# Decoder layer on 8 cores: self-attention order on TensorE rewritten, keys rounded by ScalarE instead of VectorE

**Trace summary.** One profiled execution on the slowest core, in us unless ns is written; L12 is line 12 of the kernel. 1 busy time (PEld: TensorE's weight loads), 2 busy tenths in 40 slices (PEclk: granted clock), 3 DMA queues, 4 the chain that ended last, 5 costly groups with the idle time before them and its releaser, 6 DMA issues.

```text
span 164.3 us, 3573 instructions; the slowest of 8 cores (157.4 to 164.3 us)
## 1 busy us (share of the span) xinstructions
PE 150.0 (91%) x1035; PEld 130.9 (80%) x1035; DVE 108.1 (66%) x280; ACT 91.8 (56%) x263; POOL 23.8 (15%) x36
## 2 busy tenths in 40 slices
PE   3589996885999899999999999999999999999874
PEld 3377653674998688899999998999999999999443
DVE  0303668558539577788787778887787787845532
ACT  0511477235065749658758759759758758754001
POOL 2403228048980000000000000000000000000110
PEclk9999999999569689999999999999999999999999
DMA  2989997400000000000000000000000000000000
GB/s 74 155 329 245 279 259 204 142 2 0 4 0 0 0 0 4 2 0 2 4 0 0 4 2 0 4 0 0 2 4 2 0 4 0 0 4 0 2 0 16
DMA packets 7136, 7.18 MB, mean 44 GB/s; under 512 B 781, under 2 KB 5966, under 8 KB 7118
## 3 DMA queue, kind: packets, MB, share of 16 engines
q1 hardware_dynamic: 7118, 6.96, 15.5%
HBM read 6.89 MB, written 0.07 MB: 42 GB/s over the span
## 4 chain that ended last, share of the span: by engine, by line
PE 80%; DVE 6%; issue 4%; DMA 4%; ACT 2%; POOL 1%; SPq 1%; DVEq 0%; ACTq 0%; POOLq 0%
PE ps_zy L554 19%; PE ps_t L544 14%; PE ps_s L531 8%; PE ps_s L535 8%; PE ps_s L532 7%; DMA w_pq<-in_pq 4%; PE ps_s L395 3%; PE ps_s L554 3%; PE ps_zy L511 2%; PE ps_zy L580 2%; PE ps_t L387 2%; PE ps_zy L410 1%; PE ps_s L410 1%; PE ps_t L502 1%; PE ps_s L470 1%
## 5 line engine op out<-in xcount | busy, mean ns | idle before, releaser
L784 ACT ACTIVATE pt_hi<-ps_t 128x512 fp32r<-128x512 f32 x64 | 33.1, 517 | 28.4 <-PE ps_t L544 27.6
L977 DVE TENSOR_REDUCE mx<-ps_s 128x1 f32<-128x288 f32 (+1 forms) x64 | 35.5, 572 | 15.7 <-PE ps_s L535 15.7
L1005 DVE TENSOR_TENSOR pt_lo<-ps_t,pt_hi 128x512 fp32r<-128x512 f32 x64 | 36.3, 584 | 3.5 <-ACT pt_hi L784 3.5
L773 ACT ACTIVATE probs<-ps_s,ebias 128x512 f32<-128x512 f32 (+1 forms) x64 | 37.7, 593 | 0.3 <-DVE ebias L996 0.2
L544 PE MATMUL ps_t<-ident,probs 128*128 128x128 f32 (+1 forms) x208 | 34.0, 277 | 0.5 <-ACT probs L773 0.4
L544 PEld LDWEIGHTS ps_t<-ident,probs 128*128 128x128 f32 (+1 forms) x208 | 25.5, 143 | 3.8 <-issue 1.3
L531 PE MATMUL ps_s<-ctx_hi,qf_hi 128*128 128x288 f32 (+1 forms) x64 | 26.4, 413 | 0.2 <-ACT probs L773 0.2
L554 PE MATMUL ps_zy<-pt_hi,keys_hi 128*128 128x256 f32 (+1 forms) x91 | 26.3, 289 | 0.0
L554 PE MATMUL ps_zy<-pt_lo,keys_hi 128*128 128x256 f32 (+1 forms) x91 | 26.0, 285 | 0.0
L554 PE MATMUL ps_zy<-pt_hi,keys_lo 128*128 128x256 f32 (+1 forms) x91 | 25.4, 280 | 0.0
L535 PE MATMUL ps_s<-ctx_hi,qf_lo 128*128 128x288 f32 (+1 forms) x64 | 23.0, 360 | 1.9 <-DVE qf_lo L962 1.9
(11 more groups left out here) (170 smaller groups left out, 206.1 us busy)
## 6 DMA issues: line engine op xcount, KB each, us to landing
ctx_raw<-in_ctx_t SPq DMA_DIRECT2D x1, 800.5 KB, 7.7
keys_raw<-in_ctx_k SPq DMA_DIRECT2D x1, 768.0 KB
w_pk<-in_pk SPq DMA_DIRECT2D x2, 256.0 KB, 5.8
w_pq<-in_pq SPq DMA_DIRECT2D x2, 256.0 KB, 7.1
w_pv<-in_pv SPq DMA_DIRECT2D x1, 512.0 KB, 8.9
w_wq<-in_wq SPq DMA_DIRECT2D x1, 512.0 KB, 9.8
w_po<-in_po SPq DMA_DIRECT2D x1, 512.0 KB, 10.8
w_wk<-in_wk_t SPq DMA_DIRECT2D x1, 512.0 KB, 8.5
```

The costliest lines, as they stand in the source:

```text
L773: act.activation(probs[:, u % 2, CUTS[c]:CUTS[c + 1]], ps_s[:, c, 0:w], ACT.Exp, bias=ebias[:, u:u + 1], scale=TEMP, accum_out=sums[:, u, ...
L784: act.activation(hi, src, ACT.Copy).then_inc(pthi_done, 1)
L977: return dve.tensor_reduce(mx[:, u, c:c + 1], ps_s[:, c, 0:chunk_width(c)], AX.X, ALU.max)
L1005: dve.tensor_tensor(lo, src, hi.bitcast(F32), ALU.subtract).then_inc(ptlo_done, 1)
```

**Old kernel.**

| what | value |
|---|---|
| time, median of 3 (lowest to highest) | 166.32 us (165.95 to 167.47) |
| time of the profiled execution | 165.81 us |
| its span, slowest core (all cores) | 164.3 us (157.4 to 164.3) |
| busy, TensorE / VectorE / ScalarE / GpSimd | 91% / 66% / 56% / 15% |
| last DMA wait of TensorE at the start (w_pq) | 1.6 us, ends at 8.7 us |
| logits of the last group end | 25.3 us |
| first scores of cross-attention in a row | from 40.0 us |
| granted TensorE clock 0 to 37.5 us | 1.00 |
| granted TensorE clock 42.7 to 50.2, 54 to 60 us | 0.63, 0.72 |
| granted TensorE clock 60 to 150 us | 1.00 |

**Task.**

```python
def _L0_attn_ref(x, P_q, P_k, P_v, P_o):      # 16 heads, d_k = d_v = 64
    Q = jnp.einsum('bmd,hdk->bhmk', x, P_q)
    K = jnp.einsum('bmd,hdk->bhmk', x, P_k)
    V = jnp.einsum('bmd,hdv->bhmv', x, P_v)
    logits = jnp.einsum('bhmk,bhnk->bhmn', Q, K) * math.sqrt(D_K)
    logits = jnp.where(causal[None, None], logits, -jnp.inf)
    key_weights = jax.nn.softmax(logits, axis=-1)
    o = jnp.einsum('bhmm,bhmv->bhmv', key_weights, V)   # only the diagonal weight of each row
    y = jnp.einsum('bhmv,hdv->bmd', o, P_o)
    return y
def _L0_xattn_ref(query, key, value, ...):    # 16 heads, 1601 context rows of 128
    q, k, v = query @ Wq + bq, key @ Wk + bk, value @ Wv + bv
    attn = softmax(q k^T / 8); out = attn v
    out = out @ Wo + bo + query
    return layernorm(out) * ln_gamma + ln_beta
def _L0_ffn_ref(x, w_gate, w_up, w_down):     # hidden 384, int weights / 127
    return (silu(x @ wg.T) * (x @ wu.T)) @ wd.T
x = x + _L0_attn_ref(_layernorm(x), ...)
x = x + _L0_xattn_ref(_layernorm(x), ctx_1024, ctx_1024, ...)
x = x + _L0_ffn_ref(_layernorm(x), ...)
```

**Change tried.** The loads of w_pq go ahead of those of w_pk, the context's ahead of w_po and the biases. TensorE runs 20 matmuls whose result nobody reads after the first transposes; logits of group 0 come before self_q(1) and wait only for the first copy of keys; logits run in a row, then the diagonal (in `ps_s[:, 0]`), then both halves of values. x is added by a matmul with the identity into the bank of the output projection, and its moments are taken from PSUM. VectorE rounds the context one group earlier, GpSimd splits it before it copies biases. The keys are rounded by ScalarE, behind the copies of o_self_t, and no longer by VectorE behind xt1. Two one-column scalar_tensor_tensor operations in exp_bias become tensor_scalar.

```diff
--- before.py
+++ after.py
@@ -200,6 +200,7 @@
             return CUTS[c + 1] - CUTS[c]
 
         WARM = 26
+        FIRST_WARM = 20
         FIRST_ORDER = (2, 0, 1, 3)
         TAIL_WARM = 22
         TG = -(-KT // 4)
@@ -230,15 +231,15 @@
             load(mask_got, mask_in[:, :], mask)
             for k in range(2):
                 cols = slice(k * BANK, (k + 1) * BANK)
+                load(pq_got[k], w_pq[:, cols], pq[:, cols])
                 load(pk_got[k], w_pk[:, cols], pk[:, cols])
-                load(pq_got[k], w_pq[:, cols], pq[:, cols])
             load(pv_got, w_pv[:, :], pv)
             load(wq_got, w_wq[:, :], wq)
+            load(ctx_got, ctx_raw[:, 0:SK], ctx_t)
             load(po_got, w_po[:, :, :], po.rearrange("(c p) d -> p c d", p=P))
             load(bias_got, bq_c[:, :], bq_t)
             load(bias_got, bk_c[:, :], bk_t)
             load(bias_got, bv_c[:, :], bv_t)
-            load(ctx_got, ctx_raw[:, 0:SK], ctx_t)
             load(wk_got, w_wk[:, :, :], wk_t)
             load(wo_got, w_wo[:, :, :], wo.rearrange("(c p) d -> p c d", p=P))
             load(wv_got, w_wv[:, :, :], wv_t)
@@ -298,6 +299,10 @@
                 pool.tensor_tensor(qk_prod[:, half, :], qs[:, half, :], ks[:, half, 0:P], ALU.mult).then_inc(prod_done, 1)
                 pool.wait_ge(prod_done, k + 1)
 
+            pool.wait_ge(ctxhi_done, 1)
+            pool.tensor_tensor(ctx_lo[:, :], ctx_raw[:, :], ctx_hi[:, :].bitcast(F32),
+                               ALU.subtract).then_inc(ctx_split, 1)
+            pool.wait_ge(ctx_split, 1)
             pool.wait_ge(bias_got, 48)
             for a in range(2):
                 rows = slice(a * DK, (a + 1) * DK)
@@ -306,10 +311,6 @@
             pool.tensor_copy(bk_heads[DK:P, :, 1], bk_c[DK:P, :]).then_inc(bk_done, 1)
             pool.wait_ge(bk_done, 1)
 
-            pool.wait_ge(ctxhi_done, 1)
-            pool.tensor_tensor(ctx_lo[:, :], ctx_raw[:, :], ctx_hi[:, :].bitcast(F32),
-                               ALU.subtract).then_inc(ctx_split, 1)
-            pool.wait_ge(ctx_split, 1)
             inverse_root(2)
 
             then(pool.memset(ones[:, :], 1.0))
@@ -399,7 +400,7 @@
             def logits(g):
 
                 pe.wait_ge(qs_done, g // 2 + 1)
-                pe.wait_ge(ks_done, (2, 2, 4, 4)[g])
+                pe.wait_ge(ks_done, (1, 2, 4, 4)[g])
                 if g == 3:
                     pe.wait_ge(es_done, 4)
                 for a in range(2):
@@ -414,11 +415,11 @@
 
             def diagonal(k):
 
-                pe.wait_ge(qs_done, 2)
+                pe.wait_ge(es_done, 8)
                 pe.wait_ge(ones_done, 1)
                 pe.wait_ge(prod_done, k + 1)
                 for p in range(k * NP // 2, (k + 1) * NP // 2):
-                    mm = pe.matmul(ps_t[1][:, 2 * p:2 * p + 2], qk_prod[:, p, :], head_ones[:, :], start=True,
+                    mm = pe.matmul(ps_s[:, 0, 2 * p:2 * p + 2], qk_prod[:, p, :], head_ones[:, :], start=True,
                                    stop=True)
                 mm.then_inc(diag_mm, 1)
 
@@ -427,35 +428,38 @@
                 pe.matmul(ps_t[n][:, :], xt0[:, 0:P], w_pv[:, n * BANK:(n + 1) * BANK], start=True,
                           stop=True).then_inc(vs_mm, 1)
 
+            for _k in range(FIRST_WARM):
+                pe.matmul(ps_t[1][:, 0:P], ident_b[:, :], ident_b[:, :], start=True, stop=True)
             pe.wait_ge(xt0_dve, 1)
             self_q(0)
             pe.wait_ge(xt0_act, 1)
             self_k(0)
             self_k(1)
-            self_q(1)
             pe.wait_ge(mask_done, 1)
             logits(0)
+            self_q(1)
             self_k(2)
             self_k(3)
             logits(1)
+            logits(2)
+            logits(3)
+            diagonal(0)
+            diagonal(1)
             pe.wait_ge(pv_got, 16)
             values(0)
-            logits(2)
-            diagonal(0)
-            logits(3)
-            diagonal(1)
+            values(1)
 
             pe.wait_ge(es_done, 12)
             pe.wait_ge(wq_got, 16)
-            pe.transpose(ps_s[:, 3, 0:P], w_wq[:, 0:P], ident[:, :]).then_inc(wqt_mm, 1)
-            pe.wait_ge(gap_done, 1)
-            values(1)
-
-
+            pe.transpose(ps_s[:, 2, 2 * P:3 * P], w_wq[:, 0:P], ident[:, :]).then_inc(wqt_mm, 1)
+
+            pe.matmul(ps_s[:, 3, 0:P], ident[:, :], x_in[:, 0, :], start=True, stop=False)
             pe.wait_ge(po_got, 16)
 
             def turn_self(g):
                 pe.wait_ge(os_done, g + 1)
+                if g == 2:
+                    pe.wait_ge(wqt_cp, 1)
                 for c in range(2 * g, 2 * g + 2):
                     mm = pe.transpose(turned_bank(g)[:, (c % 2) * P:(c % 2 + 1) * P],
                                       o_self[:, c * P:(c + 1) * P], ident[:, :])
@@ -467,7 +471,7 @@
                 else:
                     pe.wait_ge(ot_cp_dve, 1)
                 for c in range(2 * g, 2 * g + 2):
-                    mm = pe.matmul(ps_s[:, 3, 0:P], o_self_t[:, c, :], w_po[:, c, :], start=(c == 0),
+                    mm = pe.matmul(ps_s[:, 3, 0:P], o_self_t[:, c, :], w_po[:, c, :], start=False,
                                    stop=(c == NP - 1))
                 return mm
 
@@ -591,6 +595,7 @@
             for a in range(2):
 
                 pe.matmul(qf_bank(a)[:, 0:P], w_qk[:, a, :], xt1[:, :], start=True, stop=True).then_inc(qf_mm, 1)
+            pe.wait_ge(x1_done, 1)
             cross_q(0, 4, ps_s[:, CH - 1, :])
             pe.wait_ge(ctx_split, 1)
             for c in FIRST_ORDER:
@@ -731,6 +736,9 @@
                 act.activation(o_self_t[:, 2 * g:2 * g + 2, :],
                                turned_bank(g)[:, 0:2 * P].rearrange("p (c n) -> p c n", n=P),
                                ACT.Copy).then_inc(ot_cp, 1)
+            act.wait_ge(keys_got, 32)
+            for rows, tiles in ((P, slice(0, FT)), (KL, slice(FT, KT))):
+                act.activation(keys_hi[0:rows, tiles, :], keys_raw[0:rows, tiles, :], ACT.Copy).then_inc(keyshi_done, 1)
             act.wait_ge(wqk_mm, 1)
             act.activation(w_qk[:, :, :], ps_zy[:, :, 0:P], ACT.Copy)
             act.activation(kq_bias[:, :], ps_y[:, P:P + 2], ACT.Copy).then_inc(wqk_cp, 1)
@@ -883,7 +891,7 @@
                 if g == 0:
                     copy_k(2)
                     copy_k(3)
-                if g == 2:
+                if g == 1:
                     dve.wait_ge(ctx_got, 16)
                     dve.wait_ge(pad_done, 1)
                     dve.tensor_copy(ctx_hi[:, :], ctx_raw[:, :]).then_inc(ctxhi_done, 1)
@@ -914,11 +922,11 @@
             dve.wait_ge(diag_mm, 2)
             dve.wait_ge(nmax_done, 2 * GROUPS)
             dve.tensor_tensor(gap[:, :].rearrange("p (g a j) -> p g a j", a=2, j=2),
-                              ps_t[1][:, 0:H].rearrange("p (g j a) -> p g a j", a=2, j=2),
+                              ps_s[:, 0, 0:H].rearrange("p (g j a) -> p g a j", a=2, j=2),
                               nmx[:, :].rearrange("p (g a j) -> p g a j", a=2, j=2), ALU.add).then_inc(gap_done, 1)
             inverted = invert_sums(first_twelve)
             dve.wait_ge(wqt_mm, 1)
-            dve.tensor_copy(wq_turned[:, :], ps_s[:, 3, 0:P]).then_inc(wqt_cp, 1)
+            dve.tensor_copy(wq_turned[:, :], ps_s[:, 2, 2 * P:3 * P]).then_inc(wqt_cp, 1)
             weighed = weights(first_twelve, inverted)
             weigh_values(0, weighed)
             weigh_values(1, weighed)
@@ -932,9 +940,12 @@
             dve.tensor_copy(o_self_t[:, 2 * g:2 * g + 2, :],
                             turned_bank(g)[:, 0:2 * P].rearrange("p (c n) -> p c n", n=P)).then_inc(ot_cp_dve, 1)
             dve.wait_ge(ys_mm, 1)
-            dve.tensor_tensor(x1[:, :], ps_s[:, 3, 0:P], x_in[:, 0, :], ALU.add).then_inc(x1_done, 1)
+            moments([ps_s[:, 3, 0:P]])
+            dve.tensor_copy(x1[:, :], ps_s[:, 3, 0:P]).then_inc(x1_done, 1)
             dve.wait_ge(x1_done, 1)
-            normalise(2, [x1[:, :]], [xn1[:, :]], xn_done)
+            dve.wait_ge(rstd_done, 3)
+            dve.tensor_scalar(xn1[:, :], x1[:, :], mv[:, 0, 0:1], rstd[:, 0:1], ALU.subtract,
+                              ALU.mult).then_inc(xn_done, 1)
 
 
             def start_sums():
@@ -950,10 +961,6 @@
             dve.wait_ge(xt_mm, 1)
             dve.tensor_copy(xt1[:, :], ps_t[0][:, 0:P]).then_inc(xt_cp, 1)
 
-
-            dve.wait_ge(keys_got, 32)
-            for rows, tiles in ((P, slice(0, FT)), (KL, slice(FT, KT))):
-                dve.tensor_copy(keys_hi[0:rows, tiles, :], keys_raw[0:rows, tiles, :]).then_inc(keyshi_done, 1)
 
             def query_rest(part):
                 src, hi, lo = qf_part(part)
@@ -991,10 +998,10 @@
                     copy_share(0, 0, 4, ps_t[0][:, :])
                     dve.wait_ge(t_done, 1)
                 dve.wait_ge(dve_step, three)
-                then(dve.scalar_tensor_tensor(out=nb[:, u:u + 1], in0=mx[:, u, CH - 1:CH], scalar=mx3[:, u:u + 1],
```

(7 more changed lines are left out.)

**Predicted.** The prediction took a chain through all engines to bound the kernel until about 40 us, then TensorE, left unchanged. Terms 2.0 + 1.5 + 1.0 + 0.4 + 0.9 = 5.8 us earlier gave 160.5 us, range 157.8 to 163.8.

**Effect.** The edit saved 3.8% of the run time.

The changed kernel takes 160.07 us (median of 4, 159.4 to 161.37) against 166.41 us of the kernel before (median of 4): ratio 0.962, 95% interval 0.954 to 0.970. The profiled execution took 159.4 us; its slowest core spans 157.9 us (155.3 to 157.9), where before the cores spread from 157.4 to 164.3.

The account below looks back on a forecast made before the run.

Parts of the forecast that it names:

- Self-attention: Stages ahead of cross-attention: forecast 4.9 us of the 5.8 us, from terms of 2.0, 1.5, 1.0 and 0.4 us.
- The start of cross-attention: End of the chain-bound stage: rounding keys on ScalarE ends TensorE's 1.9 us wait for qf_lo, 0.9 us net.
- The rounding on ScalarE gives back about 1 us.: Before w_qk on ScalarE: the rounding stands ahead of it and may wait for keys to land, costing about 1 us.
- w_diag is worth 1 us.: Middle of self-attention: loading and splitting ctx earlier removes most of w_diag's overlap with GpSimd's ctx_lo, about 1 us.
- The low clock probably moves with the work.: TensorE from 42.7 to 54 to 60 us: the low granted clock probably shifts along with the work; no size given.
- Fillers are worth 2.0 us net.: Start, self_q(0) and self_k: fillers bring TensorE's fast pace forward, about 2.5 us, less about 0.5 us of delay.
- Logits in a row are worth 1.5 us.: Start of self-attention: values and diagonal leave the row of logits, VectorE and ScalarE then set the pace, about 1.5 us.
- x added by TensorE: Middle, behind the output projection: takes the 0.30 us addition and its handover out of the chain, 0.4 us.
- The other side: Late keys block ScalarE, delaying w_qk, w_vo and first queries; fillers only delay; stage ends about 1 us later, 167.5 us.

**Why the prediction was right in its time, and wrong in several of its terms.**

The forecast was 160.5 us, 5.8 us less than before; measured were 160.07 us against 166.41 us. Time and direction held, but the total came out in part by luck, since terms missed on both sides. Self-attention was to give 4.9 us of the 5.8 and gave about 1.7 to 1.9. The start of cross-attention was to give 0.9 us and gave about 4.3. (Both measured sizes are of the mean of the eight cores' spans, 162.3 us before and 156.3 us after.)

**Main cause.** Two small parts carry most of the gain: the rounding of the keys moved from VectorE to ScalarE, and two one-column scalar_tensor_tensor operations written as tensor_scalar. Alone in the kernel before they brought it to 162.16 us (median; ratio 0.965, 0.957 to 0.973), 4.4 us of some 6.3. In the traces of the whole change, 2.0 us on every core are the stretch from the first rounded queries to the scores with their remainder (3.15 to 1.12 us), and 0.8 us the next one up to the first exponential on cores at full clock (5.02 to 4.22 us). Of the other 2.0 us that arise behind the start of the second normalisation (xn1), 1.9 are clock: the stretches are that much longer on the mean of the cores than on those at full clock.

**"The rounding on ScalarE gives back about 1 us."** It gave back nothing. ScalarE took 1.67 us for what held VectorE 3.58 us, in time in which it was idle, the keys had landed, and it waited 0.84 us more for TensorE. The term was forecast as 0.9 us net and was 2.0 us, before any clock. The prediction also took the 3.58 us for the length of the work, and the trace of before speaks against it. Core 3, VectorE rounding the context, then GpSimd's bv_wo and the second, small part of the rounded keys:

```profile
24.07 0.99 DVE L889 CAST ctx_hi<-ctx_raw 128x1602 fp32r<-128x1602 f32 x1
...
35.70 1.90 POOL L317 TENSOR_TENSOR bv_wo<-w_wo,bv_c 128x1024 f32<-128x1024 f32 x1 [0.56 <-POOL ones L315]
...
37.73 1.79 POOL L321 TENSOR_TENSOR bv_wo<-bv_wo 128x512 f32<-128x512 f32 x1
...
38.33 1.28 DVE L956 CAST keys_hi<-keys_raw 65x128 fp32r<-65x128 f32 x1
```

VectorE rounded 1602 columns in 0.99 us while GpSimd waited for it, but took 1.28 us for 128 columns and ended at 39.61 us, 0.09 us behind the piece of bv_wo that ran meanwhile. So most of the 3.58 us looks like waiting for GpSimd. That is read from the trace and not shown by a run: no kernel moved bv_wo and left the rounding on VectorE, so whether that alone would have removed the stall stays open.

**The one-column operations stood in no term.** The trace before showed one column of nb taking 1.18 us on a core at full clock; it was passed over for its size in elements. With them put back the changed kernel took 1.8 to 1.9 us more (161.9 to 162.0 us), since nb then lasted 2.77 us and ended with GpSimd's keys_lo (39.94 against 39.92 us), while the tensor_scalar took 0.27 us beside the same keys_lo. The Trainium skill, "SBUF — State Buffer", section "Who interferes with whom", says that a VectorE instruction with two SBUF inputs contends with a GpSimd instruction that reads SBUF, and that one with at most one such input, outside the two-port modes, does not; the two traces agree with it. w_diag, a product of two SBUF tensors with 12 columns, looks like the same case: 1.25 us before, ending at 28.8 us with the split of the context on GpSimd, and 0.18 us after, when that split was over.

**"w_diag is worth 1 us."** The operation did shrink by that, but the gain did not reach the end: VectorE now waits 1.5 to 3.3 us for the transposed w_wq, which stands behind both halves of values, and the first weighted values start at 27.6 us, 27.5 before (means of the cores).

**"The low clock probably moves with the work."** It went away instead. Before, seven of eight cores had a mean granted clock under 0.9 in some slice between 36 and 60 us, after none had; that is 1.9 us of the mean span: 0.7 up to the first exponential (5.74 against 5.02 us on cores at full clock there) and 1.2 behind it (116.8 against 115.65 us). With only the rounding put back on VectorE, TensorE stood idle 1.9 us again on every core, the granted clock of four cores fell right behind it (to 0.55 over 40 to 50 us on core 3) and that of a fifth at 49.5 us, and the kernel took 164.15 us, 2.1 us more than the stall alone explains; it is one execution, without an interval. With only the one-column operations put back five cores had a low clock as well. So what was forecast as a stall of 1.9 us was worth 4.1 us on the slowest core and 3.2 us on the mean. Why one core falls and its neighbour with the same stall does not stays open, and idle time is not the whole condition: the kernel before plus only the fillers kept both stalls, and only one core fell late.

**"Fillers are worth 2.0 us net."** Their sign was wrong within this change. Without them the mean span was 154.3 to 155.4 us in four executions, and with them 156.0 to 156.9 us, so they cost about 1.7 us; the median of the slowest core went from 160.07 to 159.24 us. They do shorten self_k(0) and (1), 3.01 to 1.89 us on one core, but take 2.3 us at the slow pace on most cores and hold back self_q(0), whose weights now land before them: it starts at 7.3 us without and at 8.6 with. In the trace with them six of eight cores have a low clock between 16 and 32 us (three in each of two other traces with the same start), one of eight without. In the kernel before, where w_pq is awaited anyway, fillers alone gave about 2 us (ratio 0.988, 0.977 to 0.999), and not where they were forecast: xn1 came no earlier (33.9 against 33.8 us), and the gain lay behind the first scores, where the clock was no longer low.

**"Logits in a row are worth 1.5 us."** This term was not measured by itself. The step behind the logits (gap) came earlier, 24.2 against 25.3 us. The new order with its other parts, but with w_pk first and no fillers, had a mean span of 156.2 us, 1.8 us less than the kernel before with only the two parts of the main cause (158.0 us); loading w_pq first took another 1.6 us off, and the fillers gave that back.

**x added by TensorE** did what was forecast: from the end of the output projection to xn1 it takes 0.4 us less (2.16 to 1.77 us).

**The other side**, ScalarE held up by keys that land late, did not come about.

**What to carry to other kernels.**

Look in a trace for small operations that end with a large one of another engine: here one column of nb waited 2.77 us for the end of a GpSimd instruction, and with a scalar pointer in place of its second SBUF tensor the wait was gone. Before moving a long operation to another engine, compare it with the same kind of operation at a quiet time (0.99 us for 1602 columns against 3.58 us for 1536 and 128). Ask of every stall of TensorE in front of a long busy stretch not only how long it is but at what clock the work behind it runs. The same fillers gave about 2 us where TensorE waited for its weights, and cost about 1.7 us where the change made these land earlier, so try them again after each such change. A total that comes out right does not show that its terms did: size each stage by itself, over more than one execution.

**What the runs showed of the hardware that was not expected.**

- A scalar_tensor_tensor on one column lasted 2.77 us, to the end of a GpSimd tensor_tensor started 0.67 us ahead of it; as tensor_scalar with two pointer scalars it lasted 0.27 us beside the same instruction.
- The same rounding of the keys took 3.58 us on VectorE, beside GpSimd's bv_wo, and 1.67 us on ScalarE beside no GpSimd work. Its second part, 65x128, took 1.28 us on VectorE, where a cast of 128x1602 with GpSimd idle took 0.99 us.
- A stall of 1.9 us was followed at once, on four of eight cores, by a granted clock well under 1.00 on a TensorE that was then fully busy (0.55 over 10 us on core 3); three cores with the same stall stayed at 1.00 behind it.
- Twenty 128-column bf16 matmuls took 2.34 us at the slow pace on five cores and 1.28 us on two others in the same execution. On core 5 self_q(0) was still slow behind them (2.02 us against 1.16 us of self_q(1)), though TensorE had worked since 2.5 us with short gaps.
- In the changed kernel two cores of one die were granted 1.00 from 16 to 32 us while the other two of it were granted 0.71 and 0.83 on the mean.
